# Group 2's x loaded transposed, its means spread by DMA, and s of groups 0 and 2 scaled in place later

**Trace summary.** The page is one execution under the profiler, slowest core; times in us unless marked ns, Lnnn a source line. Parts: engine busy times, 40 slices in busy tenths (PEclk is TensorE's granted clock), DMA queues, the critical chain, the costliest instruction groups (busy, mean ns, idle before and its releaser), DMA issues.

```text
span 277.4 us, 3916 instructions
## 1 busy us (share of the span) xinstructions
PE 268.3 (97%) x1460; PEld 161.0 (58%) x1460; DVE 234.9 (85%) x406; ACT 172.1 (62%) x137; POOL 47.6 (17%) x114
## 2 busy tenths in 40 slices
PE   8889999999999999999989999999999999999994
PEld 7767667677668844434434444444444444478783
DVE  0788999499799999089999899988979998896996
ACT  2436599766888664776556676665656667575140
POOL 1388785030000301001020000002000000200000
PEclk9999999999999999999999999999999999999998
DMA  7995698856263999999979999999999999993122
GB/s 241 412 415 222 227 424 336 305 164 233 97 258 139 381 355 304 414 406 386 382 295 350 402 427 416 427 418 398 410 417 408 364 413 370 402 367 132 40 112 77
DMA packets 16427, 88.37 MB, mean 319 GB/s; under 512 B 2328, under 2 KB 2840, under 8 KB 8216
## 3 DMA queue, kind: packets, MB, share of 16 engines
q1 hardware_dynamic: 12672, 76.55, 70.4%
q0 software_dynamic: 3424, 11.55, 12.0%
q10 hardware_dynamic: 312, 0.02, 0.1%
HBM read 83.89 MB, written 4.23 MB: 318 GB/s over the span
## 4 chain that ended last, share of the span: by engine, by line
DVE 37%; PE 25%; DMA 20%; issue 11%; ACT 3%; POOL 2%; ACTq 1%; SPq 0%; DVEq 0%; POOLq 0%
PE bank L1003 22%; DMA h_t<-rd_dram 5%; DMA rd_dram<-rdeg 5%; DVE mask L705 3%; DVE counts_pair L712 3%; DVE parts L787 3%; DVE parts L782 3%; DVE mask L703 3%; DVE mask L700 3%; DVE mask L701 3%; DMA h_t<-rows_dram 3%; DMA out<-parts 3%; DVE xs L646 2%; DMA xs<-x_nat 2%; DVE parts L798 2%
## 5 line engine op out<-in xcount | busy, mean ns | idle before, releaser
L1003 PE MATMUL bank<-mask,ops 128*128 128x512 f16 (+1 forms) x896 | 171.5, 352 | 0.9 <-DVE mask L703 0.9
L530 ACT ACTIVATE mask<-raw,steep_bias 128x2048 f16<-128x2048 int32 x64 | 125.6, 1999 | 48.4 <-PE bank L1003 33.9
L1003 PEld LDWEIGHTS bank<-mask,ops 128*128 128x128 f16 x896 | 87.3, 98 | 83.5 <-DVE mask L703 1.7
L700 DVE TENSOR_TENSOR mask<-mask 128x1024 f16<-128x1024 f16 x32 | 21.9, 685 | 4.2 <-ACT mask L530 4.2
L982 PE MATMUL bank<-mask,ops 128*128 128x256 f16 x224 | 25.4, 273 | 0.0
L982 PEld LDWEIGHTS bank<-mask,ops 128*128 128x128 f16 x224 | 21.8, 98 | 5.2 <-issue 2.9
L705 DVE TENSOR_TENSOR mask<-mask 128x1024 f16<-128x1024 f16 x32 | 22.1, 692 | 1.1
L703 DVE TENSOR_TENSOR mask<-mask 128x1024 f16<-128x1024 f16 x32 | 21.9, 686 | 0.0
L701 DVE TENSOR_TENSOR mask<-mask 128x1024 f16<-128x1024 f16 x32 | 21.9, 685 | 0.0
L468 POOL DMA_DIRECT2D out<-parts x12 | 6.5, 545 | 83.1 <-DVE parts L798 83.1
L716 DVE TENSOR_TENSOR counts<-counts,counts_pair 128x1024 f16<-128x1024 f16 x27 | 18.7, 692 | 0.9
(11 more groups left out here) (124 smaller groups left out, 222.7 us busy)
## 6 DMA issues: line engine op xcount, KB each, us to landing
raw<-adj_t SPq DMA_DIRECT2D x64, 1024.0 KB, 8.4
parts<-x_t POOLq DMA_DIRECT2D x3, 1024.0 KB, 8.3
raw<-x_nat SPq DMA_DIRECT2D x5, 512.0 KB, 10.1
xs<-x_turned SPq DMA_DIRECT2D x5, 512.0 KB, 8.5
out<-parts POOLq DMA_DIRECT2D x8, 256.0 KB, 7.1
xs<-x_nat SPq DMA_DIRECT2D x3, 512.0 KB, 7.1
mean_wide<-rows_dram POOLq DMA_DIRECT2D x6, 256.0 KB, 5.2
h_t<-rd_dram POOLq DMA_DIRECT2D x3, 512.0 KB, 8.6
```

Of the source, the lines that this page charges most:

```text
L530: nc.scalar.activation(mask[:, u % RING, A11:A22 + 1, s * COLS:(s + 1) * COLS], raw[:, step % RAWS, :].rearrange("p (q n) -> p q n", q=4), ...
L700: nc.vector.tensor_tensor(m[:, S1], m[:, A21], m[:, A22], ALU.add).then_inc(s1_ready, 1)
L1003: last = nc.tensor.matmul(product_out(b, p), ops[:, o, t, part, :], mask[:, u % RING, slot, left:left + WIDTHS[b]], start=(t == 0 and part ...
```

**Timings so far.**

| | us |
|---|---|
| three runs | 276.56, 276.91, 277.14 (median 276.91) |
| profiled execution, its time | 279.15 |
| profiled execution, its span | 277.4 |
| PE busy in the span | 268.3 (97%) |
| DVE busy | 234.9 (85%) |
| ACT busy | 172.1 (62%) |
| PE busy from 0 to 20 us | 16.95 |
| PE busy from 20 to 77 us (the groups) | 57.0 of 57 |
| PE busy from 77 to 260 us (the large product) | 180.99 of 183 |
| PE busy from 260 to 277.4 us | 13.36 |

**Computes.**

```python
h = jnp.maximum(_layernorm(x, axis=-1), 0.0)              # x: 4096 x 256
mask = (adj > 0).astype(x.dtype)                          # adj: 4096 x 4096, int32
deg = jnp.sum(mask, axis=1, keepdims=True)
agg = mask @ h / jnp.maximum(deg, 1.0)
self_f = h @ W_self + b_self
nb_f = agg @ W_nb + b_nb
out = jnp.concatenate([self_f, nb_f], axis=-1) @ W_comb + b_comb
x = x + relu(out)
```

**Patch.**

- x of group 2 is loaded transposed too, so groups 2 to 7 take that way, and only groups 0 and 1 are transposed on TensorE. Its means are turned into a row on VectorE between the two evictions of group 0's transposed h, stored by ScalarE ahead of the normalising of group 1, and spread by GpSimd. Group 2's z is read out scaled by rstd, its s unscaled.
- s of group 0 and of group 2 is multiplied by the spread row of rstd in place, after the mean of group 5 is added. Group 0's row is spread into a slot of its own; one DMA spreads the rows of groups 2, 3 and 4.
- The chains that compute rstd on GpSimd are three instead of four (groups 0 and 1, 2 to 4, 5 to 7).
- Transposing h of group 1 goes by sides: after the first two normalised pieces the first four transposes, then the second half of group 0's s, then the other four.
- The bias columns are a small load of their own on ScalarE's queue.

```diff
-LATE = 3
+LATE = 2
+TURNING = 3
 LATER = 5
-CHAINS = ((0, 2), (2, 3), (3, 5), (5, 8))
+CHAINS = ((0, 2), (2, 5), (5, 8))
...
             for g in range(6):
                 load_x(g)
+            load_turned(2)
             load_turned(3)
             load_raw(0)
             load_x(6)
             load_x(7)
             load_turned(4)
-            sp.wait_ge(moments_ready, 5)
+            sp.wait_ge(moments_ready, 4)
             load_raw(1)
             load_turned(5)
-            sp.wait_ge(moments_ready, 7)
+            sp.wait_ge(moments_ready, 6)
...
             shift_by(1)
+            pool.wait_ge(rows_stored[0], 64)
+            spread_mean(2)
             chain_guess(1)
-            mean_of(2)
-            mean_negated(2)
-            chain_newton(1)
-            shift_by(2)
-            chain_guess(2)
-            pool.wait_ge(rows_stored[0], 64)
+            pool.wait_ge(rows_stored[1], 64)
             spread_mean(3)
             spread_mean(4)
-            chain_newton(2)
-            chain_guess(3)
-            pool.wait_ge(rows_stored[1], 64)
+            chain_newton(1)
+            pool.wait_ge(s_in_psum, 2)
+            spread_rstd(3, 0, 1)
+            chain_guess(2)
+            pool.wait_ge(rows_stored[2], 64)
             pool.wait_ge(s_in_psum, 4)
-            spread_rstd(0, 3, 2)
+            spread_rstd(0, 2, 3)
             spread_mean(5)
             spread_mean(6)
-            chain_newton(3)
-            pool.wait_ge(rows_stored[2], 64)
-            pool.wait_ge(s_in_psum, 6)
+            chain_newton(2)
+            pool.wait_ge(rows_stored[3], 64)
+            pool.wait_ge(s_scaled, 2)
             spread_rstd(1, 5, 2)
             spread_mean(7)
-            spread_first()
...
+            act.dma_start(own_b, b_columns).then_inc(bias_landed, 16)
...
+            store_rows(0, 4)
             normalise(1)
-            store_rows(0, 12)
+            store_rows(1, 12)
             take_s(0, 0)
-            normalise(2)
             act.wait_ge(zero_ready, 1)
             take_z(1)
+            make_h(2)
             take_high(0)
             take_s(0, 1)
             take_s(1, 0)
             take_s(1, 1)
             convert(0)
-            store_rows(1, 20)
+            store_rows(2, 24)
             make_h(3)
...
+            def scale_s(g):
+                dve.wait_ge(rstd_landed[3 if g == 0 else 0], 16)
+                dve.wait_ge(s_ready, 2 * g + 2)
+                s = xs[:, g, :].rearrange("p (h n) -> p h n", h=2)
+                nc.vector.tensor_tensor(s, s, rstd_wide[:, rstd_slot(g):rstd_slot(g) + 1, :].broadcast_to([P, 2, COLS]),
+                                        ALU.mult).then_inc(s_scaled, 1)
+
+            def take_ht(g, side):
+                dve.wait_ge(ht_in_psum, 2 * g + side + 1)
+                n = side if g == 0 else 6 * g - 2 + side
+                nc.vector.tensor_copy(h_t[:, g % 2, :, side * D:(side + 1) * D].rearrange("p c (q n) -> p c q n", q=2),
+                                      turn_bank(n)[:, :].rearrange("p (q c n) -> p c q n", q=2, c=KC)
                                       ).then_inc(ht_ready, 1)
...
-            take_ht_first(0)
+            take_ht(0, 0)
             take_moments(2)
-            take_ht_first(1)
+            rows_second()
+            take_ht(0, 1)
...
             take_moments(3)
             take_moments(4)
-            means(0, LATE, LATER)
+            rows_early()
             take_z_first(0)
-            take_ht(1)
+            take_ht(1, 0)
             take_z_first(1)
+            take_ht(1, 1)
...
             b_side(0)
             take_moments(5)
-            take_ht(2)
+            take_mean(2)
             b_side(1)
             take_moments(6)
             take_moments(7)
             take_mean(3)
-            means(1, LATER, GROUPS)
+            rows_late()
...
-                if g == LATER:
-                    scale_s_first()
+                if g == TURNING:
+                    scale_s(0)
+                    scale_s(2)
...
             nc.tensor.matmul(ps_cols[:, 2:3], unscale, first[:], start=True, stop=True).then_inc(cols_summed, 1)
-            transpose_h(1)
+            transpose_h(1, 0)
             make_s(0, 1)
+            transpose_h(1, 1)
             for g in range(1, GROUPS):
                 make_z(g)
-                if g + 1 < LATE:
-                    transpose_h(g + 1)
                 make_s(g, 0)
                 make_s(g, 1)
```

More of the change, by code:

```diff
@@ L59, in block_of, with gnn_kernel @@
     return max(b for b in range(BLOCKS) if FIRST[b] <= u)
-def gnn_kernel(nc, x_nat, x_turned, x_t, adj_t, w_near, w_own, out):
+def gnn_kernel(nc, x_nat, x_turned, x_t, adj_t, w_near, w_own, b_columns, out):
     D = 256
     KC = D // P
-    rows_dram = nc.dram_tensor("rows_dram", (3, 32, P), F32, kind="Internal").ap()
+    rows_dram = nc.dram_tensor("rows_dram", (4, 32, P), F32, kind="Internal").ap()
     rd_dram = nc.dram_tensor("rd_dram", (BLOCKS, 2 * COLS), F32, kind="Internal").ap()
@@ L91, in gnn_kernel @@
         shift = sb("shift", [P, LATE, 4], F32)
[L92 to L97, removed]
+        newton_a = sb("newton_a", [P, 3, 4], F32)
+        newton_b = sb("newton_b", [P, 3, 4], F32)
+        var_eps = sb("var_eps", [P, 3, 4], F32)
+        guess = sb("guess", [P, 3, 4], F32)
+        columns = sb("columns", [P, 4, 8, 4], F32)
+        rows = sb("rows", [P, 4, 32], F32)
         mean_wide = sb("mean_wide", [P, 2, COLS], F32)
@@ L113, in gnn_kernel @@
         near = stage[:, 0:1024].rearrange("p (c k n) -> p c k n", c=KC, k=2)
-        own_w = stage[:, 1024:2054]
+        own_w, own_b = stage[:, 1024:2048], stage[:, 2048:2054]
         wn_t = near[:, :, 0, :]
@@ L118, in gnn_kernel @@
         wc_own = own_w[:, 512:1024].rearrange("p (c n) -> p c n", c=KC)
-        b_cols = own_w[:, 1024:1028]
-        b_comb_cols = own_w[:, 1028:1030]
+        b_cols, b_comb_cols = own_b[:, 0:4], own_b[:, 4:6]
         abs_wn = stage[:, 2304:2816].rearrange("p (c n) -> p c n", c=KC)
@@ L133, in mean_place @@
         def mean_place(g):
-            return (0, g - LATE) if g < LATER else (1, g - LATER)
+            if g < TURNING:
+                return (0, 0)
+            return (1, g - TURNING) if g < LATER else (2, g - LATER)
         def rstd_place(g):
             if g == 0:
-                return (0, LATER - LATE)
-            return (1, 3 + g - LATE) if g < LATER else (2, g - LATER)
+                return (1, 2)
+            return (2, 3 + g - LATE) if g < LATER else (3, g - LATER)
         rstd_wide = h_t[:, :, :, :].rearrange("p r c n -> p (r c) n")
@@ L174, in z_bank @@
         def z_bank(g, side):
-            return turn_bank(6 * g + 2 + side) if g < LATE else bank[4 + side]
+            return turn_bank(6 * g + 2 + side) if g < TURNING else bank[4 + side]
         def s_bank(g, half):
@@ L179, in s_bank @@
                 return bank[g + half]
-            return turn_bank(6 * g + 6 + half) if g < LATE else bank[6 + half]
+            return turn_bank(6 * g + 6 + half) if g < TURNING else bank[6 + half]
         def h_of(g):
@@ L185, in rstd_slot @@
         def rstd_slot(g):
-            return (g - LATE + 2) % 4
+            return (g - 1) % 4 if g > 0 else 0
         def product_out(b, p):
@@ L197, in gnn_kernel @@
         rows_ready = sem("rows_ready")
-        rows_stored = [sem(f"rows_stored{i}") for i in range(3)]
+        rows_stored = [sem(f"rows_stored{i}") for i in range(4)]
         mean_landed = [sem(f"mean_landed{g}") for g in range(GROUPS)]
@@ L205, in gnn_kernel @@
         own_landed = sem("own_landed")
+        bias_landed = sem("bias_landed")
         raw_landed = [sem(f"raw_landed{i}") for i in range(RAWS)]
@@ L252, in gnn_kernel @@
         s_in_psum = sem("s_in_psum")
-        s_first_ready = sem("s_first_ready")
+        s_scaled = sem("s_scaled")
         s_ready = sem("s_ready")
@@ L346, in chain_guess @@
                 pool.wait_ge(moments_ready, end_g)
-                g = slice(first_g, end_g)
-                m = moments[:, g]
+                g = slice(0, n)
+                m = moments[:, first_g:end_g]
                 nc.gpsimd.tensor_tensor(newton_a[:, g], m[:, :, :, 1], m[:, :, :, 4], ALU.subtract)
@@ L365, in chain_newton @@
                 first_g, end_g = CHAINS[j]
-                g = slice(first_g, end_g)
+                g = slice(0, end_g - first_g)
                 pool.wait_ge(guess_ready, j + 1)
                 for i in range(2):
-                    target = guess[:, g] if i == 0 else rstd[:, g]
+                    target = guess[:, g] if i == 0 else rstd[:, first_g:end_g]
                     nc.gpsimd.tensor_tensor(newton_a[:, g], var_eps[:, g], guess[:, g], ALU.mult).then_inc(newton_ready, 1)
@@ L384, in spread_mean @@
             def spread_mean(g):
-                if g >= LATER:
-                    pool.wait_ge(mean_added, g - LATER + 1)
+                if g >= LATE + 2:
+                    pool.wait_ge(mean_added, g - LATE - 1)
```

(82 more changed lines are left out.)

**Effect.** Run time went up by 1.1%.

The changed kernel takes 279.98 us (median of 7 runs, 279.31 to 280.69), against 276.91 us for the kernel before in the same session (7 runs): a ratio of 1.0112, with a 95% interval of 1.0090 to 1.0134. It is slower by about 3.1 us, where 0.6 us less was forecast.

What follows compares the result with a forecast made beforehand. TensorE was taken to bound the kernel after the start: about 1.6 us gained by group 2, 1.2 us passing group 3's h, 0.6 us left after group 4's s, giving 276.3 us, range 275.2 to 277.6 us.

Steps and rivals of the forecast that it cites:

- TensorE reaches group 2 about 1.6 us earlier: TensorE before group 2: 0.88 us of transposes and a 1.12 us wait off, 0.3 us of new wait added.
- h of group 3 comes at about 35.7: ScalarE's remaining work ahead of group 3's h puts it at about 35.7, so only 1.2 us of gain pass.
- Group 4's s waits on the row of rstd: Group 4's s needs group 3's bank, freed by VectorE from 48.9 or 49.2; TensorE starts about 49.8, 0.6 us remain.
- strongest way to the other side: Three-group rstd spread at 11.5 us lands near 51.5, TensorE waits until 52.2, end about 278.7 us; slower had 0.20.
- Scaling s in place falls into idle time: On VectorE, multiplying s in place was claimed to fall into its idle time; no size given.

Runs made afterwards that it cites:

- four variants measured together: Changed kernel, one edit each: spreads of groups 2 and 3 omitted, 276.47 us; group 3's h before stores, 279.53; loads released late, 279.55; bias columns back, 280.04.
- fifth variant: Changed kernel with the first adjacency load held until group 2's mean landed and the second until group 3's: 279.78 us, ratio 1.0053 to the kernel before.

**Why the prediction was wrong.**

The changed kernel takes 279.98 us against 276.91. The main cause: the means of groups 2 and 3 now come to VectorE later than it wants them. VectorE stood 1.75 us in front of the first and 0.76 us in front of the second, and TensorE idled 2.9 us for what came of it. The means go from VectorE through a store and a broadcasting DMA, and these share the DMA engines with the loads of x and of the adjacency. With the two spreads left out (zeros added instead) the kernel took 276.47 us, as fast as the kernel before in the same session (276.87 us). That edit also took away half a megabyte of transfers and a spread that the kernel before has. With the spreads kept and the first adjacency loads held back behind them, TensorE's waits for groups 2 and 3 went, and the ratio to the kernel before was 1.0053 (1.0006 to 1.0100) instead of 1.0112, as another wait came up later. Putting ScalarE's stores of rows behind h of group 3, releasing the loads as late as before, or putting the bias columns back into their old load won no more than 0.5 us each.

**"TensorE reaches group 2 about 1.6 us earlier": right in size.** The terms (0.88 and 1.12 us off, 0.3 us of new wait) add up to 1.70. Between z of group 0 and s of group 1 it won 1.62 us, by the missing transposes of group 2 and the shorter wait for group 1, and the new wait was 0.31 us. The profiled execution does not show it on the clock, as it began z of group 0 1.64 us late. With the first adjacency loads held back until the means had landed, TensorE began group 3 at 35.17 us, 1.56 us ahead of the kernel before.

**"h of group 3 comes at about 35.7": this is the step that failed.** It came at 40.03 us, in an execution that had begun 1.64 us late. The step counted only ScalarE's own work and took both means as landed in time. For ScalarE's own work it was right: with the adjacency loads held back, so that VectorE waited for neither mean, h of group 3 came at 35.11 us. The path of group 2's mean (turned at 15.82, stored by 21.8, spread by 28.5) is 12.7 us long and had not been added up, while VectorE came for it 11.0 us after the turning; the first spread mean of the kernel before had 13.2 us. VectorE takes its work in order, so its 1.75 us wait for group 2 also put back the moments of groups 6 and 7, group 3's mean (0.76 us of further wait) and the turning of the next rows, to 36.27. ScalarE's stores of those rows took 2.32 us and h of group 3 stood behind them. TensorE lost 0.98 us ahead of group 2 and 1.92 us ahead of group 3, where before it had no gap from 19.7 us to the end of the groups.

**The DMA engines were left out of the sum.** In the kernel before they were only 58% busy from 20 to 28 us. In the changed kernel, with half a megabyte more of transposed x, the new spread and a load released at 26.8 instead of 30.3 us, they were 98% busy, and group 2's spread took 6.7 us. How much each adds was not measured apart; with the two spreads left out the share was 81%, with the loads released as late as before 91%. With the first adjacency load held back until group 2's mean had landed, the spread took 3.6 us, at a share of 27%. The Trainium skill, page "DMA: Bandwidth & Descriptors", section "Anatomy of one DMA — SWDGE (gpsimd) path", gives about 2 us of fixed cost for a DMA on this path; the traces do not contradict that, as the quicker of these two spreads took 3.6 us. Releasing the loads as late as before, alone, gave 279.55 us, so the early release is only a small part of it.

**"Group 4's s waits on the row of rstd": right as a mechanism, and not what decided here.** The forecast had the three-group spread at 7.67 us or more, and at 11.5 us in its strongest way to the other side. In the changed kernel it took 4.6 us, with the DMA engines 72% busy meanwhile, and TensorE did not wait on it. With the adjacency loads held back behind the means it took 9.3 us, with the DMA engines full, and TensorE lost 2.45 us of idle and 1.8 us more at half clock. The slower outcome was foreseen, at 278.7 us and a chance of 0.20, but by a wait that the changed kernel does not have.

**"Scaling s in place falls into idle time": true of the scaling, not of the last group.** The two scalings stand where VectorE had idled 3.67 us. But by group 7 VectorE had become later still, and TensorE waited 0.74 us for the last low parts; z of group 7 was 3.70 us late and the products behind it 4.59 us. Most of that last loss is not the doing of the two means: with their spreads left out the wait was still there, 0.75 us. What it comes from was not isolated.

What is left open: in the profiles of the changed kernel and of the four variants measured together TensorE began z of group 0 1.5 to 3.9 us later than in the kernel before (12.82 us), with the first weights landing later, and putting the bias columns back did not change that (280.04 us). A fifth variant, on the chip that the second profile of the kernel before is from, did not begin late. Open too is why the kernel without the two spreads is only as fast as the kernel before, although it has the 1.6 us of the saved transposes. Its one profile, of its slowest execution, began 2.15 us late, was 1.6 us ahead at group 3 when counted from z of group 0, and then lost 1.33 us in a wait for s of group 5 and 0.9 us at group 7.

**What to carry to other kernels.**

A value that goes to another engine by way of DRAM is a path of several legs, and it is the sum of them, from the turning to the landing under the load of that moment, that must be set against the time when an in-order engine comes for it; the first wait puts back all that stands behind it in that queue. Before trading engine work for transfers, look at what the transfers share the DMA engines with, and at whether a buffer that comes free sooner will release a large load just ahead of a small one that is urgent. Where one such wait is taken away, ask what the held-back loads then collide with.

**What the runs showed of the hardware.**

The same 768 KB broadcast took 4.4 and 4.6 us where the DMA engines were 71 and 72% busy meanwhile, 6.7 to 7.7 us at 82 to 99%, and 9.3 us where they were full. One of 256 KB took 3.6 us at 27%, 6.7 us at 90% and 7.3 us at 85%. After 2.45 us of idle TensorE's granted clock was 0.52 to 0.57 (1.2 GHz instead of 2.4) for about 4 us, so that the wait cost 1.8 us more; after 1.92 us of idle in the changed kernel it stayed at 1.00. At the start the changed kernel idled 1.01 us for its weights and the clock was then 0.50 from 9 to 11 us, while with 2.37 us of idle at the same place another profile kept 1.00: the length of one gap alone did not tell which it would be.
